# Sigmoid attention: one piece of a side product per step, two side banks by turns, normalizations on GpSimd

### What does this kernel compute?

```python
h = h + _L1_attn_ref(_layernorm(h, axis=-1), ...)
h = h + _L1_ffn_ref(_layernorm(h, axis=-1), ...)

def _L1_attn_ref(x, Wq, bq, Wk, bk, Wv, bv, Wo, bo):
    q = (x @ Wq + bq).reshape(B, S, H, Hd).transpose(0, 2, 1, 3)   # k and v alike
    attn = jax.nn.sigmoid(jnp.einsum('bhqd,bhkd->bhqk', q, k) * SCALE)
    out = jnp.einsum('bhqk,bhkd->bhqd', attn, v)
    return out.transpose(0, 2, 1, 3).reshape(B, S, D) @ Wo + bo
```

### What does the change do?

A side product is cut into pieces (half a Q or K projection, one tile of 125 tokens of V or of the output projection), and a step gets one piece, after its scores and values. All side products share two banks by turns, so a product waits for the reading of the last but one. VectorE's reading is set to other steps. The twelve normalizations per batch (six of the attention's input rows, six of the rows scattered to the experts) go from VectorE to GpSimd; so does the product that gives the standard deviation. Arithmetic and stored data stay the same. The core of the diff:

```diff
-        MAKES, CLOSES = 8, 4
-        MAKE_AT = {1: 0, 2: 1, 3: 2, 4: 3, 6: 4, 7: 5, 14: 6, 16: 7}
-        CLOSE_BEFORE_AT = {0: 1, 5: 2, 11: 3}
-        CLOSE_OWN_AT = 21
+        ORDER = ("T0", "T1", "Q0", "Q1", "K0", "K1", "C0", "W1", "V0", "V1", "C1", "W0")
+        PIECES_AT = {0: (("W0", 2),), 1: (("T0", 0),), 2: (("T1", 0),), 3: (("Q0", 0),), 4: (("Q0", 1),), 5: (("Q1", 0),),
+                     6: (("Q1", 1),), 7: (("K0", 0),), 8: (("K0", 1),), 9: (("K1", 0),), 10: (("K1", 1),), 11: (("C0", 0),),
+                     12: (("W1", 0),), 13: (("W1", 1),), 14: (("W1", 2),), 15: (("V0", 0),), 16: (("V0", 1),),
+                     17: (("V0", 2),), 18: (("V1", 0),), 19: (("V1", 1),), 20: (("V1", 2),), 21: (("C1", 0),),
+                     22: (("W0", 0),), 23: (("W0", 1),)}
...
+        def side_products():
+            numbers = {}
+            for b in range(-1, BATCH + 1):
+                has_make, _, has_attend, has_close = shown(b)
+                for name in ORDER:
+                    if name in ("C0", "W1", "C1"):
+                        if has_close:
+                            numbers[b - 1, name] = len(numbers)
+                    elif name == "W0":
+                        if has_attend:
+                            numbers[b, name] = len(numbers)
+                    elif has_make:
+                        numbers[b + 1, name] = len(numbers)
+            return numbers
+        side = side_products()
+        def side_bank(b, name):
+            return ps[:, 6 + side[b, name] % 2, :]
...
+            def begin(b, name):
+                wait(pe, side_read, side[b, name] - 1)
+                return side_bank(b, name)
+            def turn(b, n):
+                bank = begin(b, f"T{n}")
+                pe.wait_ge(xn_ready, 2 * b + n + 1)
+                for i in range(H):
+                    mm = pe.transpose(bank[:, 128 * i:128 * i + TILE], xn[:, H * n + i, :], T.ident[0:TILE, 0:TILE])
+                mm.then_inc(side_done, 1)
+            def project(b, name, piece):
+                bank = begin(b, name)
+                w, h = {"Q": T.wq_sb, "K": T.wk_sb}[name[0]], int(name[1])
+                lo, hi = ((0, CUT), (CUT, HALF))[piece]
+                mm = by_blocks(bank[:, lo:hi], w[:], xnT[:, h * HALF + lo:h * HALF + hi], D, start=True, stop=True)
+                if piece == 1:
+                    mm.then_inc(side_done, 1)
+            def value_tile(b, n, i):
+                bank = begin(b, f"V{n}")
+                at = TILE * (H * n + i)
+                mm = by_blocks(bank[0:TILE, WIDE * i:WIDE * i + WIDE], xnT[:, at:at + TILE], T.wv_sb[:], TILE,
+                               start=True, stop=True)
+                if i == H - 1:
+                    mm.then_inc(side_done, 1)
...
+            def beside(b, s):
+                has_make, _, has_attend, has_close = shown(b)
+                for name, piece in PIECES_AT[s]:
+                    kind, n = name[0], int(name[1])
+                    if kind == "T" and has_make:
+                        turn(b + 1, n)
+                    if kind in "QK" and has_make:
+                        project(b + 1, name, piece)
+                    if kind == "V" and has_make:
+                        value_tile(b + 1, n, piece)
+                    if kind == "C" and has_close:
+                        counts(b - 1, n)
+                    if name == "W1" and has_close:
+                        output_tile(b - 1, 1, piece)
+                    if name == "W0" and s == 0 and has_close and has_attend:
+                        output_tile(b - 1, 0, piece)
+                    if name == "W0" and s > 0 and has_attend:
+                        output_tile(b, 0, piece)
+                        if s == STEPS - 1 and b == BATCH - 1:
+                            output_tile(b, 0, piece + 1)
...
-                    if has_make and s in MAKE_AT:
-                        make(b + 1, MAKE_AT[s], not has_attend)
-                    if has_close and s in CLOSE_BEFORE_AT:
-                        close(b - 1, CLOSE_BEFORE_AT[s])
-                    if has_attend and s == CLOSE_OWN_AT:
-                        close(b, 0)
+                    beside(b, s)
...
             def close_rsqrt(b, half):
                 pool.wait_ge(ve2_done, 2 * b + half + 1)
                 pool.tensor_tensor(half_of(rs2, half), half_of(ve2, half), T.minus_half[0:TILE, 0:H], ALU.pow).then_inc(rs2_done, 1)
-            def make_rsqrt(b):
+                pool.wait_ge(rs2_done, 2 * b + half + 1)
+                for t in range(H * half, H * half + H):
+                    norm = pool.tensor_scalar(rows[:, t, 0:D], rows[:, t, D:2 * D], mv2[:, t, 0:1], rs2[:, t:t + 1],
+                                              ALU.subtract, ALU.mult)
+                norm.then_inc(rows_ready, 1)
+            def prepare(b):
                 pool.wait_ge(ve1_done, b + 1)
                 pool.tensor_tensor(rs1[:], ve1[:], T.minus_half[0:TILE, 0:TILES], ALU.pow).then_inc(rs1_done, 1)
+                pool.wait_ge(rs1_done, b + 1)
+                pool.tensor_tensor(std[:, b % 2, :], ve1[:], rs1[:], ALU.mult).then_inc(std_ready, 1)
+                wait(pool, side_done, side[b - 1, "T1"] + 1 if b else 0)
+                for t in range(TILES):
+                    norm = pool.tensor_scalar(xn[:, t, :], T.resid[:, TILES * b + t, :], mv1[:, t, 0:1], rs1[:, t:t + 1],
+                                              ALU.subtract, ALU.mult)
+                    if t % H == H - 1:
+                        norm.then_inc(xn_ready, 1)
...
+                    close_rsqrt(b - 1, 0)
                 if has_attend:
                     if b < 2:
                         pool.wait_ge(h3_loaded[b], 16)
                     elif b == 2:
                         pool.wait_ge(h3_loaded[2], 16 * (BATCH - 2))
                     add_bias(b, 0)
+                if has_close:
+                    scatter(b - 1, 0)
+                    close_rsqrt(b - 1, 1)
                 if has_prepare:
-                    make_rsqrt(b + 2)
+                    prepare(b + 2)
+                if has_attend:
+                    add_bias(b, 1)
                 if has_close:
                     scatter(b - 1, 1)
-                if has_attend:
-                    add_bias(b, 1)
-                    close_rsqrt(b, 0)
-            make_rsqrt(0)
+            prepare(0)
...
-                for t in range(H * half, H * half + H):
-                    dve.tensor_scalar(rows[:, t, 0:D], rows[:, t, D:2 * D], mv2[:, t, 0:1], rs2[:, t:t + 1], ALU.subtract, ALU.mult)
...
-                        if s == 0:
+                        if s == 1:
+                            if has_attend:
+                                take_output(b - 1, 0)
                             take_ao(b - 1, 1)
+                        if s == 2 and has_attend:
+                            row_stats(b - 1, 0)
+                        if s == 6 and has_attend:
+                            choose(b - 1, 0)
+                        if s == 12:
+                            place_rows(b - 1, 0)
+                        if s == 15:
+                            take_output(b - 1, 1)
+                            row_stats(b - 1, 1)
+                        if s == 20:
+                            choose(b - 1, 1)
+                        if s == 22:
+                            place_rows(b - 1, 1)
+                    if has_attend and has_close and s == 4:
+                        widen_v(b, 1)
+                    if has_make:
+                        if s in (2, 3):
+                            take_turned(b + 1, s - 2)
+                        if s in (5, 7):
+                            take_projected(b + 1, f"Q{s // 7}")
                         if s == 8:
-                            choose(b - 1, 1)
-                    if has_attend and s == 1 and has_close:
-                        widen_v(b, 1)
-                    if has_make and s == 1:
-                        dve.wait_ge(xn_ready, 2 * (b + 2))
-                        dve.tensor_copy(std_now[:], std_next[:])
-                    if has_make and s in MAKE_AT:
-                        make(b + 1, MAKE_AT[s], not has_attend)
-                    if has_close and s in CLOSE_BEFORE_AT:
-                        close(b - 1, CLOSE_BEFORE_AT[s])
-                    if has_make and s in (5, 9):
-                        split(b + 1, s // 9)
-                    if has_prepare:
-                        if b == 0 and s == 12:
+                            split(b + 1, 0)
+                        if s in (9, 11):
+                            take_projected(b + 1, f"K{s // 11}")
+                        if s == 11:
+                            split(b + 1, 1)
+                        if s in (18, 21):
+                            take_values(b + 1, s // 21)
+                        if s == 23:
+                            widen_v(b + 1, 0)
+                            if not has_attend:
```

(142 more changed lines are left out.)

1 line of the change is left out of this document (removed).

### Where does the old version spend its time?

One profiled execution on the slowest core, in us unless ns is written; L12 is line 12 of the kernel. 1 busy time (PEld: TensorE's weight loads), 2 busy tenths in 40 slices (PEclk: granted clock), 3 DMA queues, 4 the chain that ended last, 5 costly groups with the idle time before them and its releaser, 6 DMA issues. The chain is left out here.

```text
span 1117.9 us, 29056 instructions
## 1 busy us (share of the span) xinstructions
PE 830.1 (74%) x10261; PEld 586.8 (52%) x10262; DVE 584.4 (52%) x2246; ACT 531.2 (48%) x995; POOL 384.6 (34%) x356
## 2 busy tenths in 40 slices
PE   3988898964103876777704999899899999459996
PEld 3777777753001554555501555455555554248996
DVE  1377767674585444333215456656556543435654
ACT  1454444451000322222201788787787889236663
POOL 2122211122102488888740012233223323224443
PEclk8999999996555899888956999999999999769999
DMA  1331111111302144334325523354353342032221
GB/s 52 96 124 39 41 42 42 28 29 42 29 0 62 29 68 85 63 62 65 34 49 135 157 58 99 92 114 106 78 120 100 72 113 54 29 100 89 90 91 41
DMA packets 73163, 78.76 MB, mean 70 GB/s; under 512 B 19611, under 2 KB 61467, under 8 KB 73059
## 3 DMA queue, kind: packets, MB, share of 16 engines
q1 hardware_dynamic: 52531, 56.93, 19.8%
q0 software_dynamic: 19136, 17.96, 8.7%
q10 hardware_dynamic: 1392, 2.45, 0.9%
HBM read 46.89 MB, written 30.83 MB: 70 GB/s over the span
## 5 line engine op out<-in xcount | busy, mean ns | idle before, releaser
L1465 ACT ACTIVATE d_weights<-d_ps 125x750 f32<-125x750 f32 x384 | 284.7, 794 | 64.2 <-PE d_ps L1346 60.5
L1346 PE MATMUL d_ps<-d_qs,d_ks 96*32 96x375 bf16 (+1 forms) x3072 | 194.1, 329 | 15.1 <-DMA d_ks<-split_k 13.0
L1413 PE MATMUL d_ps<-d_weights,d_v_wide 125*32 125x188 f32 (+2 forms) x2944 | 187.0, 330 | 0.1
L1346 PEld LDWEIGHTS d_ps<-d_qs,d_ks 96*32 96x32 bf16 (+1 forms) x3072 | 61.8, 96 | 103.2 <-ACT d_weights L1465 57.2
L1001 POOL DMA_INDIRECT residual_rows<-c_ys,c_ids_out x64 | 100.8, 1575 | 27.4 <-issue 18.6
L1413 PEld LDWEIGHTS d_ps<-d_weights,d_v_wide 125*32 125x32 f32 x2944 | 90.1, 111 | 33.6 <-ACT d_weights L1465 0.6
L535 POOL TENSOR_TENSOR rs<-ve,minus_half 125x6 f32<-125x6 f32 x24 | 32.5, 1356 | 199.2 <-DVE ve L585 199.2
L986 POOL DMA_INDIRECT c_xs<-x_rows,c_ids x64 | 63.5, 993 | 90.4 <-DVE c_ids L1118 72.1
L1091 ACT ACTIVATE c_hT<-c_ps,c_b 128x512 f32<-128x512 f32 x64 | 44.0, 687 | 96.4 <-PE c_ps L1046 96.2
L1511 POOL DMA_INDIRECT moe_rows<-d_rows,d_place x48 | 58.2, 1213 | 81.3 <-DVE d_place L1649 56.1
L1799 POOL DMA_INDIRECT out<-e_out,e_token x54 | 52.5, 972 | 79.0 <-DVE e_out L1903 78.1
(11 more groups left out here) (258 smaller groups left out, 1520.8 us busy)
## 6 DMA issues: line engine op xcount, KB each, us to landing
e_rows<-moe_rows SPq DMA_DIRECT2D x54, 128.5 KB, 2.0
split_q<-d_parts SPq DMA_DIRECT2D x8, 562.5 KB, 3.2
d_qs<-split_q SPq DMA_DIRECT2D x16, 281.2 KB
c_w<-L_ffn_W SPq DMA_DIRECT2D x16, 256.0 KB, 3.2
split_k<-d_parts SPq DMA_DIRECT2D x7, 562.5 KB, 4.1
d_ks<-split_k SPq DMA_DIRECT2D x14, 281.2 KB
xpad<-x SPq DMA_DIRECT2D x16, 187.5 KB, 3.1
x_rows<-x SPq DMA_DIRECT2D x8, 375.0 KB
```

Of the source, the lines that this page charges most:

```text
L1346: mm = pe.matmul(out[c:end], lhsT[:, c:end], rhs, tile_position=(0, c), **flags)
L1413: mm = pe.matmul(ps_ao[half][32 * j:32 * j + 32, columns], v_wide[:, i, GROUP_HEADS * g + j, :], weights[:, s % WEIGHT_RING, j, columns], ...
L1465: act.activation(weights[:, s % WEIGHT_RING, 2 * u:2 * u + 2, :], ps_scores[u], ACT.Sigmoid, scale=HEAD_D ** -0.5)\
```

### How fast was the old version?

| | |
|---|---|
| median of 3 runs | 1121.05 us (1120.98 to 1122.7) |
| profiled execution | 1119.75 us, span 1117.9 us |
| TensorE busy in the span | 830.1 us (74%) |
| VectorE | 584.4 us (52%) |
| ScalarE | 531.2 us (48%) |
| GpSimd | 384.6 us (34%) |
| first to last score product of the sigmoid attention | 610.8 to 957.2 us |

### What happened to the run time?

The kernel now needs 3.1% less time.

The kernel after takes 1087.16 us (median of 4 runs, 1086.46 to 1088.36) beside 1121.88 us before: ratio 0.9691, 95% interval 0.9674 to 0.9708, 3.1% faster.

A forecast was written before the change was run, and what follows sets the result against it. The prediction took ScalarE's sigmoids, when TensorE feeds them in time, to bound the attention stage. Seven batches gaining 5.2 us each, 36 us, less 3 us given back, gave 1121 - 33 = 1088 us, between 1076 and 1106 us in 8 of 10 cases.

The forecast's parts named there:

- Its main mechanism: In the sigmoid attention, ScalarE's sigmoids set the pace only when TensorE feeds them in time; spreading side products gives about 38.2 us per batch.
- ScalarE sets the pace when it is fed: Attention batches: 1.54 us per step, 36.9 us per 24 steps in the last batch, against about 43.4 us in full batches.
- The forecast of 38.2 us for a batch after: Full batch after the change: about 38.2 us, not 36.9, as a few late VectorE reads still hold TensorE.
- TensorE's slack: TensorE's own waits for ScalarE, 6.1 us per batch before, into which the spread pieces of side products should roughly fit.
- The difference is what whole side products at the end of a step cost: Full against last batch: the 6.5 us are whole side products' cost; ScalarE waits 8.2 us per batch for TensorE's products.
- The second bank takes most of the waits before an unread bank away: TensorE stands 3.1 us per batch before banks VectorE has not emptied; the second bank takes most of that away.
- GpSimd's normalizations cost 0.5 us each and stay off the path: Twelve normalizations per batch on GpSimd, busy 13 us of 43: estimated 0.5 us each, about 6 us, off the path.
- Seven batches gain 36 us, and 3 us are given back: Seven batches with full side work gain 5.2 us each, 36 us; a later first batch and the end give back 3 us.
- The strongest rival of the forecast: Normalizations of 1.3 us on GpSimd hold TensorE behind VectorE, some 7 us per batch: about 1135 us; chance of slower 0.08.

### Why was the prediction right, and where its reasons were not?

The prediction was 1088 us, and the kernel takes 1087.16 us. Its main mechanism held: ScalarE sets the pace, and the change lets TensorE feed it in time. Two of its reasons for that failed and three sizes were off. That the number is right to 1 us is luck: the gain and what is given back were both taken too small, and the errors cancelled.

The main cause of the 34.7 us is this: TensorE no longer keeps ScalarE waiting in the sigmoid attention. In one batch ScalarE's idle time fell from 8.9 to 2.6 us, while its work stayed at 35.6 to 35.7 us; from the first to the last score product the time fell from 346.4 to 306.1 us. Of these 40.3 us, 22.2 come from the new places of the work in the steps alone: with whole products, the old sharing of the banks and VectorE's normalizations put back, that stretch took 324.2 us. Pieces and the second bank together gave the next 10.8 us (313.4 us with VectorE still normalizing), and GpSimd's normalizations the last 7.3. These shares depend on the order in which the parts are added: with GpSimd normalizing, pieces and the second bank together are worth 17 us, as undoing either, or both, gave 322.8 to 323.4 us, and GpSimd's normalizations without them are worth 0.9.

- *ScalarE sets the pace when it is fed, 36.9 us for 24 steps, and a full batch takes 43.4 us.* The pace was about right: the last batch took 37.6 us before and 37.2 after, from the start of its first sigmoid to the end of its last. The window it was read from, 915 to 958 us, held 6 us of the batch before as well. And 43.4 was counted from activations in a cut window; from one wait of ScalarE to the same wait a batch later it is 44.3 us or a little more. The forecast of 38.2 us for a batch after was right: most take 38.1 us. TensorE's slack went into the pieces as forecast: its waits for ScalarE fell from 6.1 to 2.4 us per batch.
- *The difference is what whole side products at the end of a step cost.* This step failed. With whole products put back in the changed kernel a batch took 40.7 to 41.2 us, so cutting them is worth about 2.6 us of the 6.2, and that only with the second bank. Most of the rest was one wait per batch: before, 4.6 us passed between two of VectorE's readings of projections (output rows, statistics and the split, with 0.9 us of waiting among them), and ScalarE stood 2.6 us in one piece behind that. With the new places alone the wait is gone; with only Q, K and their readings moved two steps apart in the kernel before, it was still 1.7 to 2.1 us and the stretch of the scores 339.2 us. So spacing these products alone gave 7.2 us, all the new places 22.2. That VectorE's new order makes the rest is what the traces suggest; the new order with the products in their old places was not run.
- *The second bank takes most of the waits before an unread bank away.* This failed as a reason. In the kernel with only the new places, the banks shared as before, TensorE had no wait for VectorE's reading of a projection left. The second bank is needed for another purpose: with pieces, a product starts one step after the last, and with the old sharing of the banks TensorE waited 0.5 us before projections and 1.6 us before the output projection, which cost 17.3 us in the scores. The Trainium skill's PSUM — Partial Sum Buffer, in its summary for kernel authors, says for reading PSUM while a matmul runs to target a different bank, or at least a different quadrant, and to guard by semaphores per bank. Every kernel here has that guard; what the runs show is what waiting at it costs: these 17.3 us where products follow each other closely, and with whole products two steps apart only 0.5 us in the scores (322.8 beside 323.3 us).
- *GpSimd's normalizations cost 0.5 us each and stay off the path.* The size was off: 0.80 us each, 9.6 us per batch. Off the path was right for the batches, as GpSimd is busy 22 us of 38.3. With VectorE doing them beside pieces and two banks most batches took 39.5 us, 1.4 us more: VectorE waited 3.4 us for GpSimd's reciprocal root and then normalized for 2.3, the choice of the expert came late, and TensorE waited 1.1 us per batch for it. With whole products and the old sharing of the banks the engine made little difference (324.2 and 323.3 us).
- *Seven batches gain 36 us, and 3 us are given back.* Both terms were mis-sized, too small by 4.3 and 4.7 us: 40.3 us were gained and 7.7 given back (the stages around this one, the same code, took 1.3 us more as well; the profiled executions differ by 31.4 us, the medians by 34.7). Six batches gained 5.5 to 6.5 us each, the first only 2.8. At the start GpSimd takes 4.7 us for the first batch's normalizations where VectorE took 1.6, and the first score comes 3.0 us later; with VectorE normalizing it came 3.4 us sooner again. At the end 4.7 us were lost that the prediction did not work out.

The loss at the end is not the normalizations' doing: from the last score product to the next stage's first copy the kernel after takes 35.4 us, with the normalizations back on VectorE it still took 35.3, and the kernel before took 30.7, or 30.4 with only its Q and K projections spaced. It comes with the new order; by the traces, with that of the last rows. VectorE's choice for the last batch before, where the last score product starts at 957.2 us:

```profile
959.72 0.50 DVE L1656 SCALAR_TENSOR_TENSOR d_logits<-d_route,d_rs,d_b_r 125x8 f32<-125x8 f32 x3 [1.00 <-POOL d_rs L1502]
```

GpSimd after, and VectorE, behind the last score product at 922.4 us:

```profile
925.40 1.30 POOL L1567 DMA_INDIRECT moe_rows<-d_rows,d_place x1 [7.19 <-issue]
...
928.52 1.19 POOL L1567 DMA_INDIRECT moe_rows<-d_rows,d_place x1 [0.30 <-issue]
929.74 0.89 POOL L1544 TENSOR_TENSOR d_rs<-d_ve,minus_half 125x3 f32<-125x3 f32 x1
930.66 0.50 DVE L1710 SCALAR_TENSOR_TENSOR d_logits<-d_route,d_rs,d_b_r 125x8 f32<-125x8 f32 x3 [3.99 <-POOL d_rs L1544]
```

The choice now starts 8.2 us behind the last score product, where it started 2.5 us behind. The second half of the previous batch is placed only at step 22 now, so its three scatters stand in GpSimd's order ahead of the root that the last batch's choice waits for: 4.0 us of waiting, where it was 1.0. Another 2.6 us are that VectorE reads the last batch's first output rows at 924.5 us, 2.1 us behind that product, where it read them 0.6 us ahead of it. A kernel with scatters and root swapped at the end was not run.

The strongest rival of the forecast, 1135 us by normalizations of 1.3 us on GpSimd and TensorE held behind a late VectorE, did not come: they took 0.80 us, 60% more than estimated, and the batches after show no wait of TensorE for a late choice.

### What carries over to other kernels?

When one engine empties what another fills, look at the reader's order first: a bank is free not when its reader has time but when its reader's order comes to it (here 4.6 us after the reading before). Spreading the products and the reader's other work over the steps gained more here, 22.2 us, than cutting the products. Cutting a product to fit each step's slack paid here only with a bank to spare, because the pieces put the next product right behind the last; test such parts in pairs, as each alone gained 0.5 us or less of the scores' stretch here. Work out the first and the last batch by themselves: what is right for the steady batches put other work on the path at both ends, 7.7 us here.

### What did the runs show of the hardware?

A normalization of 125x128 by TENSOR_SCALAR with two operations takes 0.80 us on GpSimd and 0.28 us on VectorE, 2.9 times as long (4.8 and 1.7 us busy for six; a single one lasts 410 ns in VectorE's rows, where it overlaps the next). The Trainium skill's GPSIMD Engine Reference, Engine selection (4.1), puts GpSimd at about half of VectorE's speed for elementwise operations with two inputs and calls one input roughly line-rate. This case's trace, with one tensor of 128 columns and two scalars per row, does not agree with the latter (2.9 times), and the trace decides.

The stages ahead, the same code in every kernel, brought the first statistics of this stage between 581.5 and 584.9 us in the eight traces, so a difference of 3 us between whole kernels can lie outside what was changed, and the stretch of the scores was the better measure.
